# Two transposing transfers of two head rows each in place of four of one, other first steps, and a bias matmul over 128 rows

### What does this kernel compute?

```python
def reference(x, adj, ...):
    h = relu(layernorm(x))
    # two layers, each of:
    u = softmax(h @ h.T / sqrt(384)); delta = u * adj; attn = delta / (sum(delta) + 1e-10)
    ctx = (attn * upper) @ (h @ wl.T + bl) + diag(attn) * (h @ ws.T + bs) + (attn * lower) @ (h @ wr.T + br)
    h = relu(layernorm(ctx, eps=1e-12) * g + beta)
    x = x + h
    h = relu(layernorm(x))
    q, k, v = h @ Wq + bq, h @ Wk + bk, h @ Wv + bv          # 12 heads of 32
    scores = where(adj > 0, q k^T / sqrt(32) + beta * adj, -9e15)
    return x + softmax(scores) @ v
```

### What does the change do?

The four transposing transfers of one head row (196 KB each) become two of two neighbouring rows: rows 2 and 3 together, then rows 0 and 1, with two landing semaphores in place of four. The wait for the low half of row 2 alone, and that for row 1 alone, are gone from SyncE. In the first steps, the biases and norm constants of the first layer are issued three steps later; Wq, Wk and Wv are issued together at SyncE's step 5, with the attention constants; ScalarE and VectorE split the nine weights in another spread over their steps. The bias matmul of the values contracts over 128 rows in place of 64, with 1/64 in place of 1/32. Some pairs of waits on VectorE and GpSimd change places. The swapped waits in the diff are cut here.

```diff
-    bv_part, bv_ones = sb("bv_part", [64, D], F16), sb("bv_ones", [64, 128], F16)
+    bv_part, bv_ones = sb("bv_part", [128, D], F16), sb("bv_ones", [128, 128], F16)
...
-    pT_landed = [sem(f"pT_landed{r}_", 2) for r in range(ROWS)]
+    pT_landed = [sem(f"pT_landed{r}_", 2) for r in range(ROWS // 2)]
...
         def transpose_probs(dst, src, r, landed):
-            sp.dma_start_transpose(dst[:, r, :, :, :].rearrange("p a k n -> p (a k) n"),
-                                   src[:, r, :, :].rearrange("p a n -> p (a n)")).then_inc(landed, 16)
+            sp.dma_start_transpose(dst[:, r:r + 2, :, :, :].rearrange("p r a k n -> p (r a k) n"),
+                                   src[:, r:r + 2, :, :].rearrange("p r a n -> p (r a n)")).then_inc(landed, 16)
...
@@ SyncE, step @@
-                load_biases(0)
-                load_norm_constants(0)
...
                 transpose_halves(hT[0][p[3]], halves[0][p[3]], hT_landed[0][p[3]])
+            if is_step(t, 3):
+                load_biases(0)
+                load_norm_constants(0)
             if is_step(t, 4):
                 load_weights(sp, 3, 6)
...
                 load_norm_constants(1)
+            if is_step(t, 5):
+                sp.wait_ge(w_lo_made, 3)
+                load_weights(sp, 6, 9)
                 load_attention_constants()
-            if is_step(t, 5):
-                sp.wait_ge(w_lo_made, 1)
-                load_weights(sp, 6, 7)
-            if is_step(t, 6):
-                sp.wait_ge(w_lo_made, 2)
-                load_weights(sp, 7, 8)
-            if is_step(t, 7):
-                sp.wait_ge(w_lo_made, 3)
-                load_weights(sp, 8, 9)
...
-            if on[8]:
-                sp.wait_ge(p_lo_made[2], n[8])
-                transpose_probs(probsT[p[8]], prob_halves[p[8]], 2, pT_landed[2][p[8]])
...
             if on[8]:
                 if not all(on):
                     sp.wait_ge(p_lo_made[3], n[8])
-                transpose_probs(probsT[p[8]], prob_halves[p[8]], 3, pT_landed[3][p[8]])
-                sp.wait_ge(p_lo_made[1], n[8])
-                transpose_probs(probsT[p[8]], prob_halves[p[8]], 1, pT_landed[1][p[8]])
+                transpose_probs(probsT[p[8]], prob_halves[p[8]], 2, pT_landed[1][p[8]])
...
             if on[8]:
                 sp.wait_ge(p_lo_made[0], n[8])
                 transpose_probs(probsT[p[8]], prob_halves[p[8]], 0, pT_landed[0][p[8]])
@@ TensorE, step @@
-                pe.wait_ge(pT_landed[2][p[8]], loads[8])
+                pe.wait_ge(pT_landed[0][p[8]], loads[8])
                 pe.wait_ge(pT_landed[1][p[8]], loads[8])
-                pe.wait_ge(pT_landed[3][p[8]], loads[8])
-                pe.wait_ge(pT_landed[0][p[8]], loads[8])
                 apply_probs(bank[0], p[8], pv_done)
@@ ScalarE, step @@
             if is_step(t, 1):
-                split_weights(0, 3)
+                split_weights(0, 1)
+            if is_step(t, 2):
+                split_weights(1, 2)
                 scale_bias3(0)
-            if is_step(t, 3):
+                split_weights(2, 3)
+            if is_step(t, 4):
                 split_weights(3, 6)
                 scale_bias3(1)
-            if is_step(t, 4):
-                split_weights(6, 7)
+            if is_step(t, 5):
+                split_weights(6, 8)
                 scale_bqk()
-                split_bv()
-            if is_step(t, 5):
-                split_weights(7, 8)
             if is_step(t, 6):
                 split_weights(8, 9)
+                split_bv()
@@ VectorE, step: split_weights in the same spread @@
```

More of the change, by code:

```diff
@@ L443, in split_bv @@
         def split_bv():
-            nc.scalar.activation(bv_part[:, :], bv_rows[0:64, :], ACT.Copy, scale=W_SCALE).then_inc(bv_hi_made, 1)
+            nc.scalar.activation(bv_part[:, :], bv_rows[:, :], ACT.Copy, scale=W_SCALE).then_inc(bv_hi_made, 1)
         def high_columns(dst, b, j, made):
@@ L613, in split_bv @@
             dve.wait_ge(bv_hi_made, 1)
-            nc.vector.scalar_tensor_tensor(bv_part[32:64, :], bv_rows[32:64, :], W_SCALE, bv_part[32:64, :],
+            nc.vector.scalar_tensor_tensor(bv_part[64:128, :], bv_rows[64:128, :], W_SCALE, bv_part[64:128, :],
                                            ALU.mult, ALU.subtract).then_inc(bv_made, 1)
@@ L653, in step @@
             if is_step(t, 1):
-                split_weights(0, 3)
-            if is_step(t, 3):
+                split_weights(0, 1)
+            if is_step(t, 2):
+                split_weights(1, 2)
+                split_weights(2, 3)
+            if is_step(t, 4):
                 split_weights(3, 6)
-            if is_step(t, 4):
-                split_weights(6, 7)
-                split_bv()
             if is_step(t, 5):
-                split_weights(7, 8)
+                split_weights(6, 8)
             if is_step(t, 6):
                 split_weights(8, 9)
+                split_bv()
             if on[5]:
+                dve.wait_ge(diag_made[1], n[5])
                 dve.wait_ge(ctx_done[1], n[5])
-                dve.wait_ge(diag_made[1], n[5])
                 nc.vector.scalar_tensor_tensor(ctx[1][p[5]][:, :], proj[1][p[5]][:, SELF, :], diag[1][p[5]][:, :], bank[7][:, 0:D],
@@ L687, in step @@
             if on[3]:
+                dve.wait_ge(ctx_done[0], n[3])
                 dve.wait_ge(diag_made[0], n[3])
-                dve.wait_ge(ctx_done[0], n[3])
                 nc.vector.scalar_tensor_tensor(ctx[0][p[3]][:, :], proj[0][p[3]][:, SELF, :], diag[0][p[3]][:, :], bank[5][:, 0:D],
@@ L720, in step @@
             if on[5]:
+                dve.wait_ge(scaled_made[1], n[5])
                 dve.wait_ge(rstd_made[1], n[5])
-                dve.wait_ge(scaled_made[1], n[5])
                 nc.vector.scalar_tensor_tensor(y_rows[p[5]][:, :], scaled[1][p[5]][:, :], rstd[1][p[5]][:, :], shift[:, 1, :],
@@ L779, in step @@
             if on[4]:
+                dve.wait_ge(adj_loaded[1][p[4]], loads[4])
                 dve.wait_ge(e_made[1], n[4])
-                dve.wait_ge(adj_loaded[1][p[4]], loads[4])
                 mask_delta(e_rows[1][p[4]], adj_in[1][p[4]], delta[1][p[4]], delta_sum[1][p[4]], delta_made[1])
@@ L839, in step @@
                 denominator(den[0][p[9]], e_sum[0][p[9]], delta_sum[0][p[9]], den_made[0], den_sq_made[0], n[9])
+                pool.wait_ge(sq_sum_made[0], n[9])
                 pool.wait_ge(den_sq_made[0], n[9])
-                pool.wait_ge(sq_sum_made[0], n[9])
                 nc.gpsimd.tensor_scalar(var_eps[0][p[9]][:, :], sq_sum[0][p[9]][:, :], 1.0 / D ** 3, den[0][p[9]][:, 1:2],
@@ L872, in step @@
                 denominator(den[1][p[10]], e_sum[1][p[10]], delta_sum[1][p[10]], den_made[1], den_sq_made[1], n[10])
+                pool.wait_ge(den_sq_made[1], n[10])
                 pool.wait_ge(sq_sum_made[1], n[10])
-                pool.wait_ge(den_sq_made[1], n[10])
                 nc.gpsimd.tensor_scalar(var_eps[1][p[10]][:, :], sq_sum[1][p[10]][:, :], 1.0 / D ** 3, den[1][p[10]][:, 1:2],
@@ L883, in _ @@
         nc.gpsimd.memset(neg_half[:, :], -0.5).then_inc(memsets_made, 1)
-        nc.gpsimd.memset(bv_ones[:, :], 1.0 / 32).then_inc(memsets_made, 1)
+        nc.gpsimd.memset(bv_ones[:, :], 1.0 / 64).then_inc(memsets_made, 1)
         pool.wait_ge(memsets_made, 4)
```

### Where does the old version spend its time?

One profiled execution on the slowest core, in us unless ns is written; L12 is line 12 of the kernel. 1 busy time (PEld: TensorE's weight loads), 2 busy tenths in 40 slices (PEclk: granted clock), 3 DMA queues, 4 the chain that ended last, 5 costly groups with the idle time before them and its releaser, 6 DMA issues.

```text
span 1294.6 us, 39770 instructions
## 1 busy us (share of the span) xinstructions
PE 1244.7 (96%) x14144; PEld 846.4 (65%) x14144; DVE 1166.2 (90%) x4490; ACT 955.9 (74%) x3982; POOL 510.9 (39%) x972
## 2 busy tenths in 40 slices
PE   4889999999999999999999999999999999999984
PEld 2466766666676676676666666676666666667662
DVE  4579999999999999999999999999999999999995
ACT  6367777777777777777777777777777777777685
POOL 2353433443443444344343343343343344343230
PEclk9989999999999999999999999999999999999997
DMA  8336556456556546556555556545555655654665
GB/s 243 109 64 112 103 116 123 104 114 121 111 110 122 114 106 126 109 113 120 114 109 122 114 105 121 118 106 117 118 108 115 118 113 112 122 109 98 107 106 98
DMA packets 420022, 148.50 MB, mean 115 GB/s; under 512 B 365808, under 2 KB 419824, under 8 KB 419824
## 3 DMA queue, kind: packets, MB, share of 16 engines
q1 hardware_dynamic: 418624, 144.20, 54.8%
q10 hardware_dynamic: 1200, 1.77, 0.4%
HBM read 45.22 MB, written 12.58 MB: 45 GB/s over the span
## 4 chain that ended last, share of the span: by engine, by line
PE 91%; ACT 3%; SPq 2%; DMA 2%; DVE 1%; issue 0%; POOL 0%; DVEq 0%; POOLq 0%
PE bank L286 42%; PE bank L303 14%; PE bank L295 7%; PE bank L318 6%; PE bank L319 6%; PE bank L312 5%; PE bank L335 3%; PE bank L326 3%; PE bank L342 2%; PE bank L292 1%; ACT probs L453 1%; DMA bias<-in_L_gnn_bs 1%; PE bank L368 1%; PE bank L380 1%; SPq L196 1%
## 5 line engine op out<-in xcount | busy, mean ns | idle before, releaser
L286 PE MATMUL bank<-w_hi,hT 128*128 128x384 f16 x2304 | 618.5, 329 | 0.0
L286 PE MATMUL bank<-w_lo,hT 128*128 128x384 f16 x1152 | 378.2, 328 | 0.0
L286 PEld LDWEIGHTS bank<-w_hi,hT 128*128 128x128 f16 x2304 | 227.0, 99 | 139.5 <-issue 4.0
L453 ACT ACTIVATE probs<-scores,s_nbias 128x128 f32<-128x128 f32 x768 | 295.9, 388 | 0.0
L863 POOL TENSOR_SCALAR adj_bias<-adj_in 128x128 f32<-128x128 f32 x64 | 50.8, 794 | 425.0 <-DVE s_max L625 424.8
L303 PE MATMUL bank<-hT,w_hi 128*128 128x128 f16 x2304 | 199.8, 219 | 0.0
L303 PE MATMUL bank<-hT,w_lo 128*128 128x128 f16 x1152 | 196.3, 219 | 0.0
L303 PEld LDWEIGHTS bank<-hT,w_hi 128*128 128x128 f16 x2304 | 179.7, 98 | 7.8
L625 DVE CUSTOM_DVE_ANT_0 scores<-bank,adj_bias 128x128 f32<-128x128 f32 x768 | 175.6, 283 | 0.8 <-PE bank L326 0.8
L286 PEld LDWEIGHTS bank<-w_lo,hT 128*128 128x128 f16 x1152 | 113.6, 99 | 57.8 <-issue 2.8
L453 ACT ACTIVATION_READ_ACCUMULATOR probs<-scores,s_nbias 128x1 f32 x768 | 144.9, 189 | 0.0
(11 more groups left out here) (124 smaller groups left out, 2973.4 us busy)
## 6 DMA issues: line engine op xcount, KB each, us to landing
x_in<-in_x SPq DMA_DIRECT2D x128, 192.0 KB, 2.6
adj_in<-in_adj SPq DMA_DIRECT2D x192, 64.0 KB, 2.0
out<-w_room SPq DMA_DIRECT2D x64, 192.0 KB, 2.3
probsT<-prob_halves SPq DMA_TRANSPOSE x256, 2.8
hT<-halves SPq DMA_TRANSPOSE x192, 2.6
w_room<-in_L_gnn_Wl ACTq DMA_DIRECT2D x1, 576.0 KB, 4.9
w_room<-in_L_gnn_Wr ACTq DMA_DIRECT2D x1, 576.0 KB, 6.8
w_room<-in_L_gnn_Ws ACTq DMA_DIRECT2D x1, 576.0 KB, 9.2
```

The lines of the kernel that those rows point to most:

```text
L286: last = nc.tensor.matmul(dst[:, 0:D], h[:, a, k, :], w_part[b][:, n, k, :], start=(k == 0 and (a, b) == (HI, HI)), stop=(k == KT - 1 and ...
L453: last = nc.scalar.activation(probs[s][:, r, k, :], scores[s][:, r, k, :], ACT.Exp, bias=s_nbias[s][:, r, k:k + 1], scale=A_SCALE, accum_o ...
```

### How long did it take before?

| | before |
|---|---|
| time, median of 3 (lowest to highest) | 1298.47 us (1297.46 to 1299.39) |
| profiled execution: time, span | 1296.49 us, 1294.6 us |
| TensorE (PE) busy | 1244.7 us (96%) |
| VectorE, ScalarE, GpSimd busy | 1166.2, 955.9, 510.9 us |
| PE busy in 0 to 20, 20 to 40, 40 to 60, 60 to 80 us | 4.53, 16.21, 17.08, 14.12 us |
| its granted clock there | 1.00, 0.91, 0.91, 0.83 |
| PE busy in 200 to 600 us, granted clock | 400.00 us, 1.00 |
| PE busy in 1200 to 1295 us, granted clock | 72.81 us, 0.90 |

### What did the forecast say?

The prediction took TensorE, busy without a gap at about 19.3 us an item, to bound the full steps, so only start and tail move: about -6.5 us and +1 us, net -5.5 us, giving 1293 us, range 1287 to 1299.

### Faster or slower?

| | before | after |
|---|---|---|
| time, median of 4 (lowest to highest) | 1298.76 us (1297.46 to 1299.39) | 1275.66 us (1274.85 to 1276.5) |
| span of the profiled execution | 1294.6 us | 1273.8 us |
| PE busy | 1244.7 us | 1231.6 us |
| first scores matmul starts at | 84.45 us | 73.61 us |
| last `apply_probs` of the full steps starts at | 1226.44 us | 1203.24 us |

The account below looks back on a forecast made before the run.

Parts of the forecast that it names:

- -6.5 us at the start: Start-up before the first scores: earlier weight loads and later biases together take about 6.5 us off.
- +1 us in the tail: Tail: the last transfer starts about 0.8 us earlier but is 1.2 us longer, costing +1 us in all.
- a step that the forecast set to zero: Bias matmul in the full steps: the same 384 columns over 64 or 128 rows, so neutral.
- TensorE is busy without a gap in a full step: Full steps: TensorE busy about 19.3 us an item, so a change counts only if a transfer lands too late.
- Taking the loads of Wk and Wv out of the chain: Start-up chain: issued together with Wq, the loads of Wk and Wv leave it, 8.4 us off.
- a longer wait behind Wq: Start-up, in the one step that now takes two weights: about 3 us given back from the 8.4 us.
- The late biases and norm constants: Start-up, first transpose: perhaps 3 us more come off, of which later bias scaling gives back about 2.
- off the path in the full steps: Full steps: no transfer lands too late; probabilities needed about 6 us after row 0's issue land in 3 to 4.
- 1.21 us of the queue for each row: SyncE's queue in a full step: issuing each row of a transposing transfer costs 1.21 us.
- the store of the output go out 0.4 us later: SyncE's queue in a full step: with joined rows it reaches the output's store some 0.4 us later.
- the last three waits for the probabilities grow by 0.4 us each: Tail: each of the three last waits for the two-row transfer grows by about 0.4 us, +1 us in all.
- the rival of the forecast: Full steps: two-row transfers too slow or delaying the activations', half a microsecond in 64 steps, about 1325 us; slower: 0.11.

### Why was the prediction wrong: the bias matmul was taken for neutral?

The forecast was 1293 us, with 1287 to 1299 as its range, from about -6.5 us at the start and +1 us in the tail. The time was 1275.66 us.

**The main cause is a step that the forecast set to zero.** Of the 23 us, the bias matmul over 128 rows gives 12.1 by itself, and the first steps by themselves 9.4, for which the forecast had 6.5. The forecast said that the bias matmul has the same 384 columns whether it contracts over 64 or 128 rows, so it is neutral. With that matmul alone widened to 128 rows, the kernel took 1285.4 us against 1297.52, 12.1 us less, and a full step went from 19.253 to 19.043 us. The columns are indeed what a matmul costs in a run of equals: a second 64-row matmul right behind the first added only 0.16 us a step, as much as one of full height. What the count of columns leaves out is the neighbours. Going from 128 rows to 64 cost TensorE 0.11 us beyond the 0.16, and going back 0.11 us (1.57 us for nine matmuls in place of 1.46), some 0.2 us for each of 64 items, on an engine that the full steps keep busy without a gap. With the second 64-row matmul in place, the weights of a matmul of the same height as its neighbour loaded 0.16 us ahead of it, and those of a matmul of another height began together with it. That the 0.11 us are spent on this late load fits these rows, but no run shows it apart. The profile of the kernel before held both costs: 0.27 us for the bias matmul, and 1.57 us for the nine matmuls of the value product, where the same nine of another product take 1.46. The table of busy times hid it (336 ns against 329 for one matmul), because durations of overlapping matmuls don't show their spacing; the chain of waits did. The forecast's step that TensorE is busy without a gap in a full step was right, and should have led to asking what its time is made of.

The Trainium skill, page "TensorE: Matmul & The Clock Gate", section "Why this matters for your kernels", says of a single matmul over 32 rows that it takes the same time as one over 128. This case has 64 rows: the second 64-row matmul in a row, 0.16 us, agrees; the first, 0.27 us behind a matmul over 128 rows, does not, and there the measurement decides. The same page, section "Part 3: Packing small matmuls — row/col tiling", says that weight loads overlap with running matmuls only when their row groups differ; here loads of equal height ran 0.16 us ahead of their matmuls, and those of another height did not, so the traces of this kernel go the other way. The same section also lets a load run ahead when it goes to the background weight buffer; no run here shows which buffer a load used.

**The start was forecast from the right loads, with one term that did not come.** Taking the loads of Wk and Wv out of the chain was to bring 8.4 us, less 3 us for a longer wait behind Wq, so 5.4. With Wq, Wk and Wv issued together alone, the first scores came 6.1 us earlier and the time fell by 8.2 us (1291.31 against 1299.46). The longer wait behind Wq did not occur: ScalarE, which had waited 2.2, 2.6 and 8.5 us for Wq, Wk and Wv, waited for none of them. It waited 7.4 us for the load of an input, x, instead, a wait that the forecast did not have. The late biases and norm constants were to bring 3 us and give 2 back; with them alone, the first scores came 1.0 us earlier and the time fell by 2.0 us (1297.43 against 1299.46), so the net, 1 us, was about right; its two parts were not measured apart. The first steps as a whole were forecast at -6.5 us and measured -9.4 (1288.17 against 1297.52). In the full change the first scores came 10.8 us earlier, 1.4 more than with the first steps alone; in four kernels with the loads and weight splits of the kernel before, this mark lies between 83.06 and 84.92 us, so the 1.4 us is within the spread of the mark, and its cause stays open.

**The transfers of two rows were rightly taken to be off the path in the full steps, but they were mis-sized.** The forecast reckoned with 1.21 us of the queue for each row, had the store of the output go out 0.4 us later, and had the last three waits for the probabilities grow by 0.4 us each. A transfer of two rows held the queue for 1.45 us (median), and landed 3.9 us after issue where one row took 2.8. The store went out earlier, not later: 5.3 us after the issue of the second x load in the full steps looked at, where it had been 6.0 to 7.3. In the tail, from the low half of row 1 to the landing of both rows it took 4.10 us before (1284.18 to 1288.28) and 4.16 after (1263.38 to 1267.54): the last transfer now starts 0.49 us after that half in place of 1.26, and takes 3.67 us in place of 2.84, so nothing is left of the 0.4 us: the second row made the transfer 0.83 us longer, where the forecast had 1.2. The three waits came to 10.1 us before and after, and to 8.4 to 12.8 in the other kernels, with joined rows or without. With these transfers alone the kernel took 1297.67 us against 1297.52, ratio 1.0001 (0.9991 to 1.0011). That, and a step of 19.253 us as before, answers the rival of the forecast, a transfer that comes too late in every step.

The 2.4 us that the profile of the full change lost in the drain can't be put down to the joined rows. From the last `apply_probs` of the full steps to the end, the profiles had 68.2 us (before) and 70.6 (after), 71.0 with the joined rows alone, but also 72.4 with the first steps alone and 72.5 with the doubled bias matmul, both without joined rows; the three others, without joined rows too, lay between 69.3 and 70.1. What sets this length stays open.

### What carries over to other kernels?

On an engine that is busy all the time, compare the same product in two places of the chain of waits: a run of nine matmuls that takes 1.57 us here and 1.46 there names a cost that no wait and no busy share shows. Where one matmul over 64 rows stands among those over 128, filling its operands up to 128 rows cost no time on TensorE here (0.16 us, as for the second 64-row one) and saved two changes of height. When loads are moved out of a start-up chain, read the new chain for the load that it goes through next: here it was an input's load, issued behind weights and constants. And compare sums of parts in the times as well as at a mark in one profile, as a mark can move by 2 us between kernels that are alike up to it.

### What did the runs show of the hardware?

- A change of the number of rows between neighbouring matmuls cost about 0.1 us each way at a granted clock of 1.00, and the new weights' load began with its matmul and not 0.16 us ahead of it. The same 1.57 us still stand behind the scores (matmuls over 32 rows) in the kernel after, at 625.62 us. A change of the weights' columns from 32 to 128 cost as much: 0.61 us for nine matmuls behind `apply_probs`, 0.50 for the same nine elsewhere.
- A transposing transfer of two rows (twice one row's 196 KB) held SyncE's queue for 1.45 us where one row held it for 1.21, and landed after 3.9 us where one took 2.8 (medians).
- The same transposing issue, that of the third item's activations, held the queue for 1.21 us in one kernel and for 3.58 in another. In the first the queue had been idle for 1.8 us, in the second small loads had been issued right up to it; that this is the cause was not tested.
